# Dense stage of a graph network: ScalarE does both sets of squares and the first root ahead of the relu of a later tile

## What was changed

In ScalarE's step the root of tile d-1 directly follows its squares, and the relu of tile d+2 comes after the squares of y of tile d-2; the root of d-2 stays last. No instruction is added or removed, and no other engine's program changes.

```diff
                     self.squares(eng, d - 1, s, self.n1, u, self.sq1, self.sum1)
-                if self.exists(d + 2):
-                    self.relu0(eng, d + 2, slot + 2)
-                if self.exists(d - 1):
                     self.root(eng, d - 1, slot + 3, self.n1, self.sum1, self.std1)
                 if self.exists(d - 2):
                     p, s = self.rows_of(d - 2), slot + 2
                     eng.wait_ge(self.y_done, d + 3)
                     self.squares(eng, d - 2, s, self.n2, self.y[0:p, s % 4], self.sq2, self.sum2)
-                    self.root(eng, d - 2, s, self.n2, self.sum2, self.std2)
+                if self.exists(d + 2):
+                    self.relu0(eng, d + 2, slot + 2)
+                if self.exists(d - 2):
+                    self.root(eng, d - 2, slot + 2, self.n2, self.sum2, self.std2)
```

## The program it belongs to

```python
h = relu(batchnorm(x @ Wr0.T + b0)); res = h
h = relu(batchnorm(h @ Wr1.T + b1)) + res
v = h @ Wr2.T + b2
x1 = layernorm(x + v)                      # (v - mean) / sqrt(var + eps)
out = layernorm(x1 + x1 @ self_weight + bias)
```

## The kernel as it stood

| what | value |
|---|---|
| time, median of 3 runs | 3283.41 us (3276.69 to 3284.62) |
| profiled execution | 3302.56 us, span 3300.7 us |
| PE / DVE / ACT busy, 2300 to 2400 us | 98.47 / 85.90 / 87.92 us of 100 |
| granted TensorE clock there | 1.00 |
| start of one L1741 product to the next, steady | 3.48 us |
| L1741 (PE) waiting for the relu L1786, 2000 to 2640 us | 15.3 us in 9 waits, longest 1.9 us |
| first DVE reciprocal L1849 waiting for a root L1800, same window | 66.1 us in 78 waits |

### Profiler output for the unedited kernel

How to read it: one execution, slowest core, us unless ns; L and a number is a source line. 1 busy time by engine, 2 the same in 40 slices (tenths; PEclk the granted TensorE clock), 3 DMA queues, 4 the chain that set the end, 5 groups by cost and what they waited for, 6 DMA issues and landing times. The chain is left out here.

```text
span 3300.7 us, 62765 instructions
## 1 busy us (share of the span) xinstructions
PE 2848.5 (86%) x15525; PEld 2259.3 (68%) x15525; DVE 1993.9 (60%) x6882; ACT 1285.5 (39%) x5018; POOL 1683.7 (51%) x1743
## 2 busy tenths in 40 slices
PE   3898998799999989967898989999999977777765
PEld 1787787677777744436777777777777856676665
DVE  2556556455555533345656568888888824777776
ACT  0111121155555544422222248888888821000000
POOL 1777667433333366024444335555555502777777
PEclk9999999899999999988998899999999955555555
DMA  4686687677777667669999854444444343222222
GB/s 154 186 220 174 164 214 192 151 148 149 150 150 150 140 178 210 193 162 182 216 225 220 203 126 103 101 101 97 103 99 101 80 125 107 71 71 71 75 75 54
DMA packets 559421, 469.43 MB, mean 142 GB/s; under 512 B 233351, under 2 KB 453479, under 8 KB 558337
## 3 DMA queue, kind: packets, MB, share of 16 engines
q1 hardware_dynamic: 352543, 307.21, 30.9%
q0 software_dynamic: 53824, 60.41, 16.8%
q10 hardware_dynamic: 152928, 100.53, 10.5%
HBM read 299.08 MB, written 170.03 MB: 142 GB/s over the span
## 5 line engine op out<-in xcount | busy, mean ns | idle before, releaser
L1984 POOL DMA_INDIRECT layer_A<-agg,slot_idx x196 | 196.3, 1001 | 382.5 <-PE layer_pA L1996 189.5
L277 PE MATMUL final_run_sums<-final_M,final_run_R 128*128 128x64 f32 x980 | 220.6, 422 | 144.3 <-DMA final_M<-msg_by_rel,final_idx 140.7
L1320 POOL DMA_INDIRECT layer_Z<-agg,layer_idx x196 | 187.0, 954 | 305.2 <-DMA layer_Z<-x_src 257.6
L2204 POOL DMA_INDIRECT x_by_rel<-dense_x,rel_pos x196 | 193.5, 987 | 274.9 <-DVE dense_x L2267 230.1
L277 PEld LDWEIGHTS final_run_sums<-final_M,final_run_R 128*128 128x128 f32 x980 | 212.8, 331 | 157.1 <-issue 154.2
L2435 POOL DMA_INDIRECT final_M<-msg_by_rel,final_idx x196 | 201.7, 1029 | 175.9 <-DMA final_idx<-out_home 116.8
L1440 DVE BATCH_NORM_STATS2 statD<-layer_pH 128x512 f32 (+1 forms) x196 | 136.7, 697 | 235.8 <-PE layer_pH L1342 235.8
L871 ACT ACTIVATE sums_xT<-sums_pRel,b_pair 128x256 f32<-128x256 f32 x196 | 92.8, 474 | 472.4 <-PE sums_pRel L931 468.4
L1755 PEld LDWEIGHTS dense_pU<-U_h,dense_dh 128*128 128x128 f32 x1568 | 237.1, 191 | 20.7
L854 POOL DMA_INDIRECT sums_Z<-in_x,sums_dst_i x196 | 205.3, 1048 | 83.3 <-issue 59.3
L2194 POOL DMA_INDIRECT dense_A<-agg,slot_idx x196 | 190.5, 972 | 99.4 <-issue 59.4
(11 more groups left out here) (366 smaller groups left out, 7189.7 us busy)
## 6 DMA issues: line engine op xcount, KB each, us to landing
layer_run_dst_tile<-dst_flat SPq DMA_DIRECT2D x98, 256.0 KB
h_dst<-bn_h SPq DMA_DIRECT2D x98, 256.0 KB
sums_xd<-in_x SPq DMA_DIRECT2D x195, 128.0 KB
xT_dense<-sums_xT ACTq DMA_DIRECT2D x195, 128.0 KB
layer_xT<-xT_dense SPq DMA_DIRECT2D x195, 128.0 KB
out<-dense_o SPq DMA_DIRECT2D x195, 128.0 KB
dense_xT<-xT_dense ACTq DMA_DIRECT2D x179, 128.0 KB
sums_run_dst_tile<-dst_flat SPq DMA_DIRECT2D x49, 256.0 KB
```

Source lines behind the costliest of these rows:

```text
L277: eng.matmul(self.place(slot, j), self.R[:, slot, self.FIRST[i] + j - i, :], message(i), start=j == 0 and i == 0, stop=False)
L1984: eng.indirect_dma_start(A[:, slot, j, :], None, agg1, bass.IndirectOffsetOnAxis(ap=slot_idx[:, t:t + 1], axis=0))\
L2204: eng.indirect_dma_start(x1_by_rel, bass.IndirectOffsetOnAxis(ap=rel_pos[:, t:t + 1], axis=0), x1[:, slot, j, :], None).then_inc(scattered ...
```

## Timing with the edit

The kernel now needs 0.69% more time.

The kernel after took 3301.95 us (median of 6 runs, 3296.24 to 3307.08), the kernel before 3280.05 us in the runs beside it (6 runs, 3272.0 to 3284.62). The ratio is 1.0069, 95% interval 1.0051 to 1.0086: slower by some 22.6 us (21.9 by the two medians).

What follows compares the result with a forecast made beforehand. TensorE was taken to set the dense stage's pace, with ScalarE nearly as full. Steady steps, 6 to 9 us over 196 tiles, and loop turns, 6.5 us, summed to about +14 us: 3297 us, range 3281 to 3316.

Steps and rivals of the forecast that it cites:

- The slack of 0.77 us: Dense stage: before, the relu ends 0.77 us ahead of the Wr1s product reading it; the change was to use this up.
- The chain is 3.52 us: ScalarE's queue from one Wr1s product through pU's squares, root, y's squares and relu to the next: 3.52 against 3.48 us.
- The other terms of the sum: ScalarE's step: squares of pU about 0.83 us, root to root 1.27, relu 0.78, hand-off 0.05.
- Half of the overshoot: Dense steps: the circle through u spans two steps, so half of the 0.04 us overshoot is paid each step.
- a broken matmul pipeline: TensorE's steps: perhaps 0.03 to 0.05 us with the half overshoot; together 6 to 9 us over 196 tiles.
- Each turn of the loop costs 0.65 us more: Ten loop turns: ScalarE stands still 2.7 us; without slack TensorE loses some 0.65 us more each, 6.5 us in all.
- Nothing on the path waits for VectorE's first root: VectorE gets its first root about 1 us earlier, but nothing on the path waits for it, so no gain.

## Afterwards

### Why the prediction held, and where its terms were off

The kernel became slower by 22.6 us (ratio 1.0069), against some 14 us forecast; the measured 3301.95 us lies in the forecast range of 3281 to 3316. The main cause: ScalarE's queue from the end of the pU matmuls to the end of the relu got longer than TensorE's step. From one Wr1s product to the next this chain takes 3.66 us, the matmuls alone 3.48. With only the issue of the xT load taken out of that queue, and all activations in the changed order, steady steps returned to 3.48 us and the time to 0.9971 of before; with the chain made 0.34 us longer (the relu behind the second root as well) the steps went to 4.00 and 3.58 us and the ratio to 1.016.

- **The slack of 0.77 us that the relu had ahead of the Wr1s product is used up.** Right. Before, the relu of the first layer began as soon as its own matmuls had ended; after, it begins 2.85 us into the step (2391.82 against the product's 2388.97), where it had been 1.93, and ends 0.05 us before a product that is already late.
- **The chain is 3.52 us.** This is the term that was mis-sized: it is 3.66. The forecast took 0.20 us from the end of the pU matmuls to ScalarE and then 0.39 for the issue of the xT load. But the load also holds ScalarE's queue with two register instructions ahead of its issue (46 and 29 ns long, 0.13 us with the gaps). In the kernel before they ran beside a root; in the changed one nothing hides them, and the issue starts 0.33 us after the product. For the last load, which stands behind the loop and has no such instructions, it was 0.20 us, and with the load moved behind the relu the first square started after 0.20 us. That they work out the tile's address in the loop is likely, but not shown. The other terms of the sum were right to 0.03 us. The Trainium skill's page "Perfetto Trace Analysis" (section "DMA Instruction — HWDGE (DVE, Sync)") says that the sequencer is free for its next instruction only at the end of such an issue. By that rule, the trace agrees: issue 0.34 to 0.35 us, the next activation 0.39 to 0.40 after the issue's start.
- **Half of the overshoot is paid a step, plus something for a broken matmul pipeline.** The form was right, the size was not. Steps alternate between 3.66 (the chain) and 3.58 (a step after a wait, 0.10 longer than the 3.48 without), 3.62 on average. Over all steps outside the turns and the stage's start the mean rose from 3.487 to 3.614 us: 0.127 times 183 steps is 23.3 us, where 6 to 9 had been forecast. Of the 0.14 us between 3.62 and 3.48, 0.09 is half of the chain's overshoot of 0.18 (forecast: 0.02, half of 0.04), and 0.05 is half of the restart's 0.10, which comes with every second step once the chain is too long at all (forecast: 0.01 to 0.03).
- **Each turn of the loop costs 0.65 us more, 6.5 in all.** Wrong. The interval at a turn is 5.34 us before and 5.34 after (means of nine; the loop jumps back nine times, not ten). The forecast saw the slack go, but held ScalarE's stop at its old place. The stop itself did not change: from ScalarE's branch to its next instruction it is 2.43 to 2.80 us before and 2.43 to 2.78 after. But the root that now stands behind the relu has nothing left to wait for, so the branch is reached while the relu still runs (2395.48, the relu ends at 2396.04), where it used to start with the last root (2405.35 and 2405.28). So 0.5 us of the stop is hidden: from the end of the last relu before the turn to the end of the first behind it took 6.15 us before (2404.11 to 2410.26) and 5.66 after (2396.04 to 2401.70). That gave back most of the lost slack, 0.60 us at this turn (0.77 less 0.17). The Trainium skill's page "Runtime: NRT & Kernel Launch" (section "Instruction fetch mechanics") says that a taken branch to code that isn't at hand stops an engine until it is fetched. The traces agree in that the stops follow the nine jumps back alone: at the tenth branch, which falls through, the next load issue of the kernel before came 0.08 us behind it. No run here shows what is fetched.
- **Nothing on the path waits for VectorE's first root.** Right for this kernel: the root came earlier, VectorE's wait for it fell from 66.1 to 13.5 us, and nothing was gained. VectorE's new wait for the Wr1s product (60.7 us) costs nothing either: with the load behind the relu it was still 54.6 us, and the loss was gone. With the first root put back behind the relu, which makes VectorE wait for it again (66.8 us) but shortens the chain by 0.35 us, the time was 1.0006 of before: the chain counts, VectorE's wait doesn't.

The sum came near partly by luck, because two errors went against each other: steady steps cost 14 to 17 us more than forecast, the turns 6.5 less. The profiles add up: 23.3 us for the steps and 0.9 in the stage's start, less 1.8 for one step at a granted clock of 0.57 that only the profile of before has, are the 22.4 us of the dense stage.

### What to carry to other kernels

When two engines feed each other every step, write down for each hand-over the full queue that stands between the signal and the answer, DMA issues and exposed waits included, and compare it with the step of the bounding engine. Here reordering was free while the queue was shorter, and cost time in all steps once it was longer, plus 0.10 us after each wait. Count a DMA with all that it puts on the queue (here 0.53 us, not the 0.35 of its row), and place it behind the answer, not in front: here that alone turned a time of 1.0069 of the kernel before into 0.9971. And look at the spacing of starts, since TensorE's busy share stayed at 98% while the kernel lost 22 us.

### What the runs showed of the hardware

- A load issued by ScalarE in the loop brought two register instructions of 46 and 29 ns with it. With the load at the head of the queue, the next activation started 0.73 us after TensorE's next product, and 0.20 us after it without the load: 0.53 us for an issue whose row says 0.34 to 0.35. Behind the loop the same issue started 0.13 us earlier.
- With the load behind the relu in program order, its issue ran beside the squares ahead of it (2306.14, the relu started at 2306.40) and cost the activations nothing.
- A TensorE step that follows even a short wait took 3.58 us in place of 3.48, with its first pair of matmuls drawn as 1.13 in place of 1.02 us, at a granted clock of 1.00.
- Behind a jump back in a 16-step loop ScalarE stood still for 2.4 to 2.8 us, VectorE for 0.3 (its branch at 2406.1, the next instruction at 2406.4). At the branch that ends the loop neither did. How long the stop shows depends on what is still running when the branch is reached: 2.98 us from the start of the last root to the next load issue before, 2.48 after.
- Behind one turn of the kernel before, after 1.90 us of idle time, TensorE's granted clock was 0.57 for 4 us and one step took 5.28 us in place of 3.48. Nine turns of the changed kernel, with intervals of up to 5.60 us, show nothing of the kind.
